# Taking the attention's query tiles in the order 1, 0, 2, 3 in a macaron block

## The edit

The third and fourth query tiles change places: 1, 0, 2, 3 in place of 1, 0, 3, 2. With that the hand-written order of all engines changes from group 3 on. Tile 1's x (chain 2 of the x quantization) is quantized between the maxima of tile 3. The third PSUM bank for scores serves groups 4, 5 and 7 to 9 instead of 4 to 6. Feed-forward n = 6 (now tile 2) uses the hyperbolic tangent in the table that the exponentials use, as n = 4 and 5 do, and is written between tile 3's groups; the Silu table is loaded behind it. The feed-forwards 6 and 7 move to PSUM banks 0 and 2, and TensorE's waits and unread products ahead of their transposes change with that.

```diff
@@ -51,11 +51,12 @@
 NEG = -1e30
 
 
-ORDER = [1, 0, 3, 2]
+ORDER = [1, 0, 2, 3]
 GROUPS = [(qt, kt) for qt in ORDER for kt in range(qt + 1)]
 NG = len(GROUPS)
 LAST_GROUP = [max(u for u, g in enumerate(GROUPS) if g[0] == qt) for qt in ORDER]
-ST_WIDE = range(4 * HG, 7 * HG)
+ST_WIDE = list(range(4 * HG, 6 * HG)) + list(range(7 * HG, 10 * HG))
+ST_FIRST_WIDE = 6 * HG
 PR_SLOTS = 3
 
 
@@ -102,7 +103,7 @@
 
 
 
-WARM_X = [6, 0, 0, 0, 0, 0, 3, 10]
+WARM_X = [6, 0, 0, 0, 0, 0, 0, 8]
 WARM_H = [16, 0, 0, 0, 0, 0, 4, 8]
 
 
@@ -180,7 +181,7 @@
 
         def ffn_bank(n):
 
-            return (0, 2, 4, 6, 0, 2, 6, 4)[n]
+            return (0, 2, 4, 6, 0, 2, 0, 2)[n]
 
 
         def gate_ps(n):
@@ -189,7 +190,7 @@
         def hT_ps(n):
             return PS[:, ffn_bank(n), 0:IPAD]
 
-        last_hT_ps = PS[:, 3, P:IPAD]
+        last_hT_ps = PS[:, 4, P:IPAD]
 
         def up_ps(n):
             return PS[:, ffn_bank(n) + 1, 0:I]
@@ -517,30 +518,30 @@
             copy_yT(1)
             exps(4)
             exps(5)
-            exps(6)
             copy_xT(4)
+            copy_pv(2)
+            tanhs(4)
+            exps(6, range(2))
+            copy_xT(5)
+            copy_yT(2)
+            exps(6, range(2, HG))
             exps(7, range(2))
-            tanhs(4)
-            exps(7, range(2, HG))
-            copy_pv(2)
-            copy_xT(5)
-            exps(8, range(2))
             tanhs(5)
             magnitudes_h(4)
-            copy_yT(2)
-            exps(8, range(2, HG))
-            exps(9)
-
+            exps(7, range(2, HG))
+            exps(8)
+            copy_hT(4)
+            exps(9, range(2))
             magnitudes_h(5)
+            exps(9, range(2, HG))
+            copy_xT(6)
             copy_pv(3)
-            copy_hT(4)
+            tanhs(6)
             copy_hT(5)
             copy_yT(3)
+            magnitudes_h(6)
             nc.scalar.activation(spare[:, :], half[:, 0:1], ACT.Silu)
-            copy_xT(6)
-            silus(6)
             copy_xT(7)
-            magnitudes_h(6)
             silus(7)
             copy_hT(6)
             magnitudes_h(7)
@@ -851,69 +852,73 @@
             moments(3)
             maxima(20)
             attn_residual(1)
+            variance(3)
             maxima(21)
-            variance(3)
+            x_hat(4)
             maxima(22)
-            x_hat(4)
-            maxima(23)
             quantize_x("amax", 2)
-            maxima(24)
-            maxima(25)
             dve.wait_ge(s_attn, 2)
             statistics(4)
             quantize_x("rec", 2)
             moments(4)
+            maxima(23)
             quantize_x("norm", 2)
             variance(4)
             quantize_x("abs", 2)
             quantize_x("add", 2)
+            maxima(24)
+            quantize_x("take", 2)
+            quantize_x("back", 2)
+            maxima(25)
             x_hat(5)
-            side_by_side(("x", 2, ("take", "back")), ("x", 3, ("amax", "rec", "norm", "abs", "add", "take", "back")))
+            for step in ("amax", "rec", "norm", "abs", "add", "take", "back"):
+                quantize_x(step, 3)
+            y_normalize(2)
             gate_sigmoid(4)
             up_gate_sigmoid(4)
             heads_of(("amax", 4), ("rec", 4), ("norm", 4))
-            y_normalize(2)
+            attn_residual(2)
+            dve.wait_ge(s_attn, 3)
+            statistics(5)
+            moments(5)
+            variance(5)
+            quantize_h("add", 4)
+            x_hat(6)
+            quantize_h("take", 4)
+            quantize_x("amax", 4)
             gate_sigmoid(5)
             up_gate_sigmoid(5)
-            heads_of(("amax", 5), ("add", 4))
-            attn_residual(2)
-            heads_of(("take", 4))
-            dve.wait_ge(s_attn, 3)
-            statistics(5)
-            heads_of(("rec", 5))
-            moments(5)
-            heads_of(("norm", 5))
-            variance(5)
-            heads_of(("back", 4))
-            x_hat(6)
-            heads_of(("add", 5))
-            quantize_x("amax", 4)
-            heads_of(("take", 5))
-            heads_of(("back", 5))
+            quantize_h("back", 4)
             quantize_x("rec", 4)
+            quantize_h("amax", 5)
+            quantize_x("norm", 4)
+            quantize_h("rec", 5)
+            quantize_x("abs", 4)
+            quantize_h("norm", 5)
+            for step in ("add", "take", "back"):
+                quantize_x(step, 4)
+            ffn_residual(4)
+            heads_of(("add", 5), ("take", 5), ("back", 5))
+            gate_sigmoid(6)
+            up_gate_sigmoid(6)
             y_normalize(3)
-            for step in ("norm", "abs", "add"):
-                quantize_x(step, 4)
+            heads_of(("amax", 6), ("rec", 6), ("norm", 6))
             attn_residual(3)
-            quantize_x("take", 4)
             dve.wait_ge(s_attn, 4)
             statistics(6)
             moments(6)
-            quantize_x("back", 4)
             variance(6)
-            ffn_residual(4)
+            quantize_h("add", 6)
             x_hat(7)
-            side_by_side(("x", 5, ("amax", "rec", "norm")))
+            for step in ("amax", "rec", "norm", "abs", "add", "take", "back"):
+                quantize_x(step, 5)
             ffn_residual(5)
-            quantize_x("abs", 5)
-            gate_up(6)
-            side_by_side(("x", 5, ("add", "take", "back")), ("h", 6, ("amax", "rec", "norm", "add", "take")))
-            quantize_h("back", 6)
+            heads_of(("take", 6), ("back", 6))
             gate_up(7)
             gate_up(8)
             side_by_side(("h", 7, ("amax", "rec", "norm")), ("h", 8, ("amax", "rec", "norm")))
+            ffn_residual(6)
             side_by_side(("h", 7, ("add", "take", "back")), ("h", 8, ("add", "take", "back")))
-            ffn_residual(6)
             ffn_residual(7)
 
         @block.tensor
@@ -947,10 +952,8 @@
                 elif n == 4:
                     pe.wait_ge(s_smr, SCORE_STEPS)
                     pe.wait_ge(s_n2, QT)
-                elif n == 6:
-                    pe.wait_ge(s_pvc, QT)
-                elif n == 7:
-                    pe.wait_ge(s_attn, QT)
+                elif n >= 6:
+                    pe.wait_ge(s_res, n - 1)
                 keep_warm(ffn_bank(n), WARM_X[n])
                 pe.wait_ge(s_xq, chain_of(n) + 1)
                 nc.tensor.transpose(xT_ps(n), xq[:, n, :], ident[:, :]).then_inc(s_xTp, 1)
@@ -1060,6 +1063,8 @@
                     at = u * HG + hg
                     if kt == 0 and hg == 0:
                         pe.wait_ge(s_nl[qt], 16 * NPARTS)
+                    if st_bank(at) == 7 and at > ST_FIRST_WIDE:
+                        pe.wait_ge(s_attn, 3)
                     if st_former(at):
                         pe.wait_ge(s_exp, st_former(at))
                     elif at in ST_WIDE:
@@ -1095,7 +1100,7 @@
                 if i:
                     pe.wait_ge(s_attn, i)
                     if i == 2:
-                        pe.wait_ge(s_exp, ST_WIDE[-1] + 1)
+                        pe.wait_ge(s_exp, ST_FIRST_WIDE)
                 else:
                     pe.wait_ge(s_pl, QT * HG)
                 for j in range(HPG):
@@ -1204,43 +1209,46 @@
             project(1)
             scores(4, first)
             streams(22)
-            streams(23)
             scores(4, second)
             values_weighted(3)
+            streams(23)
+            scores(5, first)
             streams(24)
-            scores(5, first)
-            streams(25)
             scores(5, second)
             values_weighted(4)
-            scores(6)
+            streams(25)
             values_weighted(5)
             x_transposed(4)
+            gates(4)
+            y_transposed(2)
+            keep_warm(3, 2)
+            scores(6, first)
+            x_transposed(5)
+            yn_transposed(2)
+            scores(6, second)
+            gates(5)
+            project(2)
             scores(7, first)
-            gates(4)
+            values_weighted(6)
             scores(7, second)
-            values_weighted(6)
-            x_transposed(5)
             scores(8, first)
-            y_transposed(2)
-            gates(5)
+            values_weighted(7)
             scores(8, second)
-            yn_transposed(2)
-            values_weighted(7)
-            project(2)
-            scores(9)
+            h_transposed(4)
+            scores(9, first)
             values_weighted(8)
+            downs(4)
+            scores(9, second)
+            x_transposed(6)
+            gates(6)
             values_weighted(9)
-            h_transposed(4)
+            h_transposed(5)
             y_transposed(3)
-            h_transposed(5)
+            downs(5)
             keep_warm(4, 1)
             yn_transposed(3)
             keep_warm(4, 1)
             project(3)
-            downs(4)
-            downs(5)
-            x_transposed(6)
-            gates(6)
             x_transposed(7)
             gates(7)
```

## The program it belongs to

```python
def reference(x, Wc_down, Wq_up, Wkv_up, Wc_proj, w_gate, w_up, w_down):   # x: 8 x 512 x 128
    x = x + 0.5 * ffn(layernorm(x))
    x = x + attention(layernorm(x))        # 16 heads of 8, one k and v for all heads, causal softmax
    x = x + 0.5 * ffn(layernorm(x))
    return x

def ffn(x):                                # 128 -> 352 -> 128
    gate, y = fp4_linear(x, w_gate), fp4_linear(x, w_up)
    return fp4_linear(silu(gate) * y, w_down)

def fp4_linear(x, w):                      # both sides quantized in blocks of 16 to the FP4 grid
    return fp4(x) @ fp4(w).T

def fp4(x):                                # per block of 16
    scale = max(abs(x)) / 6
    return nearest_on_grid(abs(x) / scale) * sign(x) * scale
```

## The kernel as it stood

| | before |
|---|---|
| time, median of 3 (range) | 121.59 us (121.44 to 122.78) |
| the profiled execution, its own time | 121.95 us |
| its span, slowest core (all cores) | 120.1 us (117.5 to 120.1) |
| TensorE products busy | 95.1 us, 79% |
| VectorE busy | 89.4 us, 74% |
| ScalarE busy | 61.3 us, 51% |
| chain that ended last | TensorE 53%, VectorE 15%, issue 13%, ScalarE 8%, DMA 6% |
| score maxima (VectorE, L721) | 44, 25.7 us busy |
| exponentials (ScalarE, L439) | 40, 21.8 us busy, mean 598 ns |
| unread products (TensorE, L939) | 85, 25.1 us busy |

### One profiled run, no edit

The page is one execution under the profiler, slowest core; times in us unless marked ns, Lnnn a source line. Parts: engine busy times, 40 slices in busy tenths (PEclk is TensorE's granted clock), DMA queues, the critical chain, the costliest instruction groups (busy, mean ns, idle before and its releaser), DMA issues.

```text
span 120.1 us, 2348 instructions; the slowest of 8 cores (117.5 to 120.1 us)
## 1 busy us (share of the span) xinstructions
PE 95.1 (79%) x597; PEld 51.3 (43%) x597; DVE 89.4 (74%) x256; ACT 61.3 (51%) x129; POOL 13.9 (12%) x29
## 2 busy tenths in 40 slices
PE   0295199887998769977589999897898987988792
PEld 0031144553573655755256536333334314644451
DVE  4049897794998376989886897797867787686960
ACT  3100723526172658597396914576787774522330
POOL 6605950000002002000000000010200020100000
PEclk9999855999999999999999999999999999999999
DMA  1899200000000000000000000000000000010001
GB/s 23 212 198 180 49 0 3 0 0 0 0 3 0 5 0 3 0 5 1 3 1 5 0 0 3 0 8 0 6 0 0 0 5 0 0 31 15 0 9 35
DMA packets 3739, 2.41 MB, mean 20 GB/s; under 512 B 656, under 2 KB 3728, under 8 KB 3728
## 3 DMA queue, kind: packets, MB, share of 16 engines
q1 hardware_dynamic: 3200, 2.02, 8.5%
q10 hardware_dynamic: 528, 0.26, 0.9%
HBM read 0.94 MB, written 0.26 MB: 10 GB/s over the span
## 4 chain that ended last, share of the span: by engine, by line
PE 53%; DVE 15%; issue 13%; ACT 8%; DMA 6%; SPq 1%; POOL 1%; DVEq 1%; ACTq 0%; POOLq 0%
PE PS L939 9%; PE PS L1089 7%; DMA w_raw<-w_gate_up 5%; PE PS L962 5%; DVE nmax L721 4%; PE PS L1073 4%; PE PS L963 4%; PE PS L1077 3%; PE PS L1049 3%; PE PS L1010 2%; PE PS L978 2%; ACT PR L439 2%; PE PS L1111 1%; PE PS L1102 1%; PE PS L1047 1%
## 5 line engine op out<-in xcount | busy, mean ns | idle before, releaser
L939 PE MATMUL PS<-ident_bf 128*128 128x512 bf16 x85 | 25.1, 443 | 6.0 <-POOL ident_bf L339 5.3
L721 DVE TENSOR_REDUCE nmax<-PS 128x1 f32<-128x512 f32 (+3 forms) x44 | 25.7, 634 | 4.6 <-PE PS L1049 3.2
L439 ACT ACTIVATE PR<-PS 128x512 f32<-128x512 f32 x40 | 21.8, 598 | 9.0 <-PE PS L1073 6.7
L939 PEld LDWEIGHTS PS<-ident_bf 128*128 128x128 bf16 x85 | 8.9, 109 | 17.0 <-issue 11.3
L324 POOL TENSOR_TENSOR rstd<-var,minus_half 128x1 f32<-128x1 f32 (+2 forms) x7 | 5.0, 709 | 89.8 <-DVE var L573 89.8
L1089 PE MATMUL PS<-PR,V 128*32 128x512 f32 x80 | 10.5, 604 | 0.0
L423 ACT CAST Q<-PS 48x512 bf16<-48x512 f32 x16 | 8.9, 583 | 1.0 <-PE PS L1010 0.8
L1049 PE MATMUL PS<-K,Q 112*128 112x384 bf16 (+1 forms) x32 | 8.8, 297 | 0.0
L1073 PE MATMUL PS<-Q,K 114*128 114x512 bf16 x24 | 7.6, 378 | 1.3 <-DMA Q<-n_part 0.8
L962 PE MATMUL PS<-wT,xqT 128*128 128x352 f32 x16 | 6.4, 483 | 1.9 <-ACT xqT L391 1.8
L1048 PE MATMUL PS<-K,Q 112*128 112x128 bf16 x32 | 7.0, 220 | 0.0
(11 more groups left out here) (134 smaller groups left out, 170.8 us busy)
## 6 DMA issues: line engine op xcount, KB each, us to landing
Q<-mask_row SPq DMA_DIRECT2D x1, 1024.0 KB, 9.4
w_raw<-w_gate_up SPq DMA_DIRECT2D x1, 320.0 KB, 4.8
X<-x ACTq DMA_DIRECT2D x1, 256.0 KB, 6.2
out<-X SPq DMA_DIRECT2D x4, 64.0 KB, 1.6
w_raw<-w_down SPq DMA_DIRECT2D x1, 176.0 KB, 6.6
Q<-n_part SPq DMA_DIRECT2D x8, 4.0 KB, 1.7
wproj<-wc_proj SPq DMA_DIRECT2D x1, 64.0 KB, 5.7
w_raw<-w_gate_up SPq DMA_DIRECT2D x1, 32.0 KB, 6.1
```

The source lines that it names most:

```text
L439: nc.scalar.activation(PR[:, u % PR_SLOTS, hg, :], PS[:, st_bank(at), :], ACT.Exp, scale=SCALE).then_inc(s_exp, 1)
L721: nc.vector.tensor_reduce(nmax[:, qt, h0:h0 + heads], scores, AX.X, ALU.max, negate=True).then_inc(s_smr, 1)
L939: nc.tensor.matmul(PS[:, bank, :].rearrange("p (n c) -> p n c", c=P), ident_bf[:, :], ident_bf[:, :].unsqueeze(1).to_broadcast([P, 4, P]), ...
```

## Forecast, written ahead of the run

The last stretch was taken as a relay of VectorE maxima, ScalarE exponentials, attention's tail and feed-forward, not one full engine. 1.6 + 1.8 + 0.7 + 1.2 = 5.3 us gave 126.9, cut to 125.8 us for idle gaps; range 121.5 to 129.0.

## On the chip

Run time went up by 9.3%.

The kernel after takes 132.59 us (median of 4, 132.06 to 133.62) against 121.52 us (median of 4) for the kernel before: a ratio of 1.093, 95% interval 1.089 to 1.097, 11.1 us slower. The profiled execution took 132.12 us, its slowest core spanned 130.2 us.

A forecast was written before the change was run, and what follows sets the result against it.

The forecast's parts named there:

- Exponentials end 1.6 us later: Attention's last exponentials: later maxima and more exponentials, less tile 1's early multiplications, should end them about 1.6 us later, not 3.5.
- four more exponentials behind the last maxima: ScalarE with tile 3 last: sixteen exponentials instead of twelve behind the last maxima, 4 of 0.55 us, 2.2 us more.
- narrower maxima of tile 2: VectorE's score maxima: tile 2's narrower ones release it earlier, within a net 1.0 to 1.5 us later last maxima.
- tile 1's quantization among them: VectorE among the maxima: six added steps of 0.29 us, partly in gaps; last maxima net 1.0 to 1.5 us later.
- tile 1's products, done during the maxima's transfer: TensorE awaiting the maxima's transfer: tile 1's multiplications done there, so exponentials end about 1.6 us later, not 3.5.
- Gate and up products ahead of the last values: TensorE's order: last values wait for tile 2's gate and up products, 0.83 + 0.59 us; plus 1.8 with the copy.
- sigmoid ahead of the last y normalization: Attention's end: tile 2's sigmoid product stands ahead of the last y normalization, plus 0.7 us.
- Tail plus 1.2 us at full clock: Last feed-forward: tile 2's own feed-forward leaves the tail, but a late residual exposes eight filler products; net plus 1.2 us.
- 1.6 us or more on top at half clock: Tail: TensorE idles about 5 us ahead of the filler products; if its clock halves, 1.6 us or more are added.
- The two terms that were named: Tail: residual to last x quantized needs some 0.7 us less alone; eight filler products behind the wait expose 1.7 us.
- The sum of 126.9 to 128.5 us: Whole kernel: terms add 5.3 us, giving 126.9 us, up to 128.5 with the lower clock.
- The strongest rival: ScalarE during the maxima: tile 2's exponentials fill its idle time, attention ends no later, 120.4 us; over 1% faster 0.12.

## Looking back

### Why the prediction was wrong

The prediction had the direction: slower, 125.8 us with a range to 129.0. Measured were 132.6 us, 11.1 us more than before.

The largest single cause is the order of the tiles: 4.4 of the 11.0 us of the stages from the first score maximum to the last residual. With the order alone changed in the kernel before, the time went from 121.3 to 128.0 us; with unread products that keep TensorE's clock up in its waits it still took 126.5 us, 5.0 us more. By the stages 1.2 us of that lie in the last tile's maxima, which are now the wide ones (512 keys in place of 384), and 3.1 us between them and the last exponential. These 3.1 us are not more exponentials: 17 start behind the last maxima with either order, and ScalarE is busy for 11.6 and 11.7 us there. They are waiting: with tile 3 third, five of its exponentials were left to run while the last maxima were transferred; with tile 2 third, one is left, and ScalarE idles 5.8 us of that stage in place of 2.7. The two longest pieces are 2.2 us ahead of the first exponential that needs the last maxima and 1.9 us behind a TensorE product that waits for tile 2's values to be copied, an instruction that had kept its old place. That the idle time comes from the missing cover is read from the traces; no run filled it.

The other 6.6 us came with the new places in the engines' programs. Up to the last exponential the new schedule lost 1.0 us more in sum, and a further 2.1 us up to the last attention residual and 3.5 us in the tail (from that residual on) come on top.

Step by step:

- **Exponentials end 1.6 us later: wrong, 5.4 us.** This is the step that failed, and three of its terms did. First, the prediction charged four more exponentials behind the last maxima, 2.2 us. The stage behind the maxima did grow by 2.2 us (14.34 to 16.57), but that is luck: sixteen exponentials start there in place of 17, and ScalarE's idle time grew from 2.7 to 4.9 us. Second, narrower maxima of tile 2 were to release the others earlier; on cores at full clock the stage up to the third tile's maxima kept its length (25.4 us), because VectorE waits there for scores: its idle time ahead of maxima grew from 3.6 to 5.3 us. Wider maxima and tile 1's quantization among them then put the fourth maxima 2.9 us later in their stage, not 1.0 to 1.5; 1.2 of that the order alone shows, so 1.7 us go with the quantization put there. Third, tile 1's products, done during the maxima's transfer, were to save 1.9 us. Against the order alone with TensorE kept busy the stage behind the maxima is only 0.9 us shorter (16.6 against 17.5 us).
- **Gate and up products ahead of the last values 1.8 us, sigmoid ahead of the last y normalization 0.7 us: nearly right.** From the last exponential to the copy of the last values it took 1.5 us longer, from there to the normalization 0.55 us.
- **Tail plus 1.2 us at full clock, 1.6 us or more on top at half clock: the mechanism was right, the case of full clock did not occur.** (The two terms that were named, 0.7 us less and 1.7 us more, give 1.0.) The late residual did expose the eight unread products, the clock did fall in the idle stretch of 5.9 us ahead of them, and the products took 3.57 us, not 1.7. The tail lost 3.5 us. With that residual issued before tile 3's x is normalized, and 24 unread products that wait for nothing filling TensorE's idle stretch, the kernel took 129.5 us, and on every core 0.5 us from the last x quantized to the copy of its transpose and 8.8 us from there to the last residual, close to the 0.5 and 8.6 us before the change.
- **The sum of 126.9 to 128.5 us was then cut to 125.8** because idle gaps of VectorE and ScalarE might take part of it up. No row stood behind that cut, and the gaps took up nothing: busy times stayed, waiting grew.

Against the sum's 5.3 us the stages show 11.0: 3.8 more up to the last exponential, 0.4 less up to the last attention residual, 2.3 more in the tail.

The strongest rival was that tile 2's exponentials would fill ScalarE's idle time during the maxima, so that attention ends no later. Half of it occurred: all twelve ended before the last maxima were written. That left ScalarE nothing to do during the transfer, and its idle time ahead of the exponentials grew from 9.0 to 12.0 us over the whole kernel.

What stays open: the 2.1 us up to the last attention residual come with the new places and not with the order, as the order alone leaves that stage at 5.1 us; that it is tile 2's products and sigmoid was read from the chain, and no run put them back. Of the 2.9 us of the fourth maxima, the share of the quantization rests on comparing the order alone with the kernel after, and on one run in which the quantization stood behind the maxima and their stage was 1.5 us shorter. Whether another schedule would bring back the order's 4.4 us was not tried beyond the runs here.

### What to carry to other kernels

When items pass through a serial stage whose last result has to be transferred, see to it that work of an earlier item is left for the engine that waits: here five exponentials of the larger tile covered the transfer, and with the smaller tile in its place ScalarE idled 2.2 us ahead of the first exponential behind the transfer. Count what an engine still has to do behind the stage, and not only what depends on it: the exponentials that need the last maxima rose from twelve to sixteen, those that start behind them did not rise. A semaphore wait that is placed ahead of filler products turns the filler from cover into path; put it behind them. When a transfer has to be waited for, look at what TensorE does in that time before moving work: a run that took tile 1's products out of the wait for the last maxima, and put the quantization behind these, was 3.6 us slower than the kernel after, though its maxima were written 1.5 us earlier.

### What the runs showed of the hardware

The same idle stretch did not cost every core the same. In the run in which the late residual was issued before tile 3's x is normalized, with the eight unread products still behind the wait for it, all cores ran one program. But the granted clock fell to half at 110.8 us on core 0 and at 117.9 us on core 7, and on cores 6 and 7 once more already behind the last maxima, where their first exponential came 1.7 us later than on the others; from the copy of the last tile's transposed x to the last residual it then took 8.8 us on one core and 12.5 us on four. As the slowest core sets the time, 3.7 us of gain in the tail of the luckiest core became 1.0 us of time. The Trainium skill, "TensorE: Matmul & The Clock Gate", Part 1: The HAM clock gate, says that the throttled state is the default which activity releases, and that the hardware's look at activity runs freely and does not restart with a kernel. The traces agree with that: where in the program the clock fell differed from core to core of one launch.

The fall can also come after TensorE is at work again: with only the order of the tiles changed in the kernel before, core 0 idled for 1.5 us of 84 to 86 us, worked 1.6 us of the next two, and had half the clock from 87.8 us on; four of the eight cores fell there and four did not. And it can stay long: in the run with the early residual, core 1 had half the clock from 110.3 to 124.0 us, with TensorE busy for 11.1 of these 13.7 us. The same page of the Trainium skill, section "HAM oscillation — how this bites in real kernels", tells of a wait for a transfer that throttles the engine, so that the next tile starts slow. The run that took tile 1's products out of the wait for the last maxima agrees, with 2.87 us of waiting and a clock of 0.50 from about 0.9 us behind it.
